# Layer 0 attention: scores in two row groups of 64 rows in place of a block-diagonal key matrix

## The chip, the cores and the metric

The kernel runs on one core of a Trainium2 chip. The metric is the device time of one execution in microseconds (us). The profile of one execution gives the start and length of every instruction on every engine. TensorE (PE in the profile) multiplies matrices: a weight load (LDWEIGHTS, the separate row PEld) puts a stationary operand into the array, then a MATMUL streams a moving operand past it into PSUM, which has eight banks here called `ps[:, b]`. VectorE (DVE), ScalarE (ACT) and GpSimd (POOL) do the elementwise work, SyncE (SP) issues most DMAs. Engines wait for each other by semaphores.

## The reference

A tower of two layers over 64 sequences of 15 tokens, 256 wide: patch embedding, layer 0 attention, layer 0 mixture of experts, layer 1 attention with quantised keys and values, layer 1 quantised feed-forward. All is fp32 but the last stage. The change touches layer 0 attention alone, which is

```
qkv = inputs @ W_qkv                      # 32 query heads, 16 key/value heads, 64 wide
k, v = repeat(k, 2), repeat(v, 2)         # two query heads share one KV head
scores = einsum('bhqd,bhkd->bhqk', q, k) / sqrt(64) + alibi bias, causal mask
out = softmax(scores) @ v                 # then out @ W_out, added to h
```

## The kernel before

The 960 tokens are held transposed, model dimension in the partitions. Four sequences of 15 form a group of 60 tokens (`GRP`), and there are 16 groups in two halves `c` of 8 (`GC`). The heads are walked in 8 pairs of KV heads (`NPAIR`): pair `i` has two KV heads of 64 rows, so a pair fills the 128 partitions, KV head `r` in rows 64`r` to 64`r`+63. Each KV head serves two query heads (`h`).

For a pair and a half, `project_qk` (L441) makes keys and both queries of 480 tokens in three PSUM banks; ACT's `copy_qk` takes them to SBUF (keys L823, queries L828). `scores` multiplies, for each of the 8 groups `g`, the queries of that group (128 rows by 120 columns: two query heads of 60 tokens) with the keys. The keys of both heads lie in the same 128 rows, so `kB` holds them as a block diagonal: in the rows of head `r` only the columns of head `r` are filled, the others are zero, and a matmul has 120 moving columns, 60 for each KV head. The zeros are set once by GpSimd (`keys_zeroed`, L1445). The first four groups go to bank 2, the others to bank 3 (L451), each bank with its own signal on `s_done`.

VectorE adds the mask (L1058, one instruction for each bank) into `sc`, takes the maximum (L1063), subtracts it (L1065); ACT takes the exponential (L841); VectorE sums (L1070) and inverts (L1072); GpSimd multiplies (`normalise`, L1454). PE transposes the probabilities (`turn_probs`, L473), ACT copies them (L837), PE weighs the values (`weigh_values`, L484), ACT copies the result (L862), PE projects it (`project_out`, L498), and VectorE adds it to `h` (L1092). `values` (L461) makes the values of a pair, copied by ACT (L851) and VectorE (L1082).

Each engine runs its own list, written out by hand: pair 0 is peeled off, pairs 1 to 7 are a loop on each engine. On PE a pass of the loop is: `project_qk(i, 0)`, `turn_probs` of the half before, `scores(i, 0)`, `project_out` and `weigh_values` of the pair before, `values(i)`, `project_qk(i, 1)`, `turn_probs`, `scores(i, 1)`, `project_out`, `weigh_values`. So between the scores of a half and the transposes of its probabilities PE has about half a pass of other work. After the loop PE finishes the last half, and nothing else is left to run while it waits for that softmax.

Elsewhere, for comparison: layer 1's `scores1` (L716) uses groups of 32 rows and outputs of 64 partitions; the experts' `down` (L618) runs over 704 rows in five pieces of 128 and one of 64; the router (L543) has only 8 moving columns.

Of the kernel before, what the change touches and what calls it, by code (L numbers as in the profile page):

```python
# [9 lines left out]
ALU = mybir.AluOpType  # L10
ACT = mybir.ActivationFunctionType
# [6 lines left out]
NC = 2  # L18
TC = T // NC
GRP = 4 * S  # L20
# [28 lines left out]
def build(nc, a, out):  # L49

    ctx = ExitStack()
    with ctx:
# [3 lines left out]
        def sem(name):  # L56
            return ctx.enter_context(nc.semaphore(name))
# [16 lines left out]
        def cut(n0, n):  # L74
            return arena[:, n0:n0 + n]
# [9 lines left out]
        ln_sq = cut(V_AT + 1920, 1920).rearrange("p (c k t) -> p c k t", c=NC, k=DK)  # L85

        qT = cut(QT_AT, 1920).rearrange("p (g h q) -> p g h q", g=NG, h=2)
        kB = cut(KT_AT, 960).rearrange("p (g r k) -> p g r k", g=GC, r=2)
        pT = cut(PT_AT, 960).rearrange("p (g q) -> p g q", g=GC)
        vB = cut(V_AT, 2048).rearrange("p (g d) -> p g d", g=NG)  # L90
        oT = cut(OT_AT, 1920).rearrange("p (h t) -> p h t", h=2)
# [102 lines left out]
        wqkv_in, wout_in, expert_in = sem("wqkv_in"), sem("wout_in"), sem("expert_in")  # L194
        out_done = sem("out_done")
        ones_set, hn_zeroed, blocks_zeroed = sem("ones_set"), sem("hn_zeroed"), sem("blocks_zeroed")
        keys_zeroed = sem("keys_zeroed")
        tok_done, h_added = sem("tok_done"), sem("h_added")
        ln_mean, ln_xc_set, ln_sq_set = sem("ln_mean"), sem("ln_xc_set"), sem("ln_sq_set")
        ln_var, ln_sd_set, ln_rs_set, hn_set = sem("ln_var"), sem("ln_sd_set"), sem("ln_rs_set"), sem("hn_set")  # L200
# [43 lines left out]
        def bank(b, n=TC):  # L244
            return ps[:, b, 0:n]
# [159 lines left out]
        def _(pe):  # L405
# [38 lines left out]

            def scores(i, c, first):
                pe.wait_ge(qk_copied, 6 * i + 3 * c + 3)
                for b in range(2):
                    if not (first and c == 0):
                        pe.wait_ge(s_masked, 4 * i + 2 * c - 1 + b)
                    for g in range(4):  # L450
                        mm = pe.matmul(ps[0:2 * GRP, 2 + b, g * 120:(g + 1) * 120],  # L451
                                       qT[:, c * GC + 4 * b + g, :, :].rearrange("p h q -> p (h q)"),
                                       kB[:, 4 * b + g, :, :].rearrange("p r k -> p (r k)"), start=True, stop=True)
                    mm.then_inc(s_done, 1)

            def values(i):
                for vb in range(2):
# [347 lines left out]
        def _(act):  # L805
# [8 lines left out]
            def copy_qk(i, c, first, banks):  # L814
                for n in range(3):
                    act.wait_ge(qk_done, 6 * i + 3 * c + n + 1)
                    if n == 0:
                        if first and c == 0:
                            act.wait_ge(keys_zeroed, 1)
                        else:  # L820
                            act.wait_ge(s_done, 4 * i + 2 * c)
                        for r in range(2):
                            ins = act.activation(kB[HD0 * r:HD0 * (r + 1), :, r, :],  # L823
                                                 ps[HD0 * r:HD0 * (r + 1), banks[n], 0:TC]
                                                 .rearrange("p (g k) -> p g k", g=GC), ACT.Copy)
                        ins.then_inc(qk_copied, 1)
                    else:
                        act.activation(qT[:, c * GC:(c + 1) * GC, n - 1, :],  # L828
                                       bank(banks[n]).rearrange("p (g q) -> p g q", g=GC), ACT.Copy,
                                       scale=HD0 ** -0.5).then_inc(qk_copied, 1)  # L830
# [194 lines left out]
        def _(dve):  # L1025
# [23 lines left out]
            def mask_and_max(i, c, first):  # L1049
                n = 2 * i + c  # L1050
                if first:
                    dve.wait_ge(mask0_in, 16)
                    dve.wait_ge(blocks_zeroed, 2)
                else:
                    dve.wait_ge(t_done, 2 * n - 2)
                for b in range(2):
                    dve.wait_ge(s_done, 2 * n + b + 1)
                    dve.tensor_tensor(  # L1058
                        sc[0:120, c, 4 * b:4 * b + 4, :, 0:GRP],
                        ps[0:120, 2 + b, 0:TC].rearrange("p (g r k) -> p g r k", g=4, r=2),  # L1060
                        mask0[0:120, i, :, :].unsqueeze(1).broadcast_to([120, 4, 2, GRP]), ALU.add).then_inc(s_masked, 1)
                dve.wait_ge(s_masked, 2 * n + 2)
                dve.tensor_reduce(stat0[0:120, c, 0, :], rows(c), AX.X, ALU.max).then_inc(s_max, 1)  # L1063
                dve.wait_ge(s_max, n + 1)
                dve.tensor_tensor(rows(c), rows(c), stat(c, 0), ALU.subtract).then_inc(s_less, 1)  # L1065
# [375 lines left out]
        @block.gpsimd  # L1441
        def _(pool):
            pool.memset(ones[:, :], 1.0).then_inc(ones_set, 1)
            pool.wait_ge(tok_done, DK * NC)
            pool.memset(kB, 0.0).then_inc(keys_zeroed, 1)  # L1445
            pool.wait_ge(hn_set, 2)
            pool.memset(vB, 0.0).then_inc(blocks_zeroed, 1)
            pool.memset(sc[:, :, :, :, GRP:GP], 0.0).then_inc(blocks_zeroed, 1)

            def normalise(i, c):  # L1450
                n = 2 * i + c
                pool.wait_ge(rec_done, n + 1)
                part = sc[0:120, c, :, :, 0:GRP].rearrange("p g r k -> p (g r) k")
                pool.tensor_tensor(part, part, stat0[0:120, c, 2, :].unsqueeze(2).broadcast_to([120, 2 * GC, GRP]),  # L1454
                                   ALU.mult).then_inc(prob_set, 1)

            with pool.Fori(0, NPAIR) as i:
                normalise(i, 0)
                normalise(i, 1)

            def load_rows(t):
                pool.indirect_dma_start(
                    out=x_in_sb[:, t % 2, :], out_offset=None, in_=hs,
                    in_offset=bass.IndirectOffsetOnAxis(ap=row_in[:, t:t + 1], axis=0)).then_inc(x_loaded[t % 2], 16)

            def store_rows(t):
                pool.wait_ge(y_copied, t + 1)
                pool.indirect_dma_start(  # L1470
                    out=ys, out_offset=bass.IndirectOffsetOnAxis(ap=row_out[:, t:t + 1], axis=0),
                    in_=y_sb[:, t % 2, :], in_offset=None).then_inc(y_stored[t % 2], 16)

            pool.wait_ge(rows_stored, 16)
            pool.wait_ge(rows_in_set, 1)
            load_rows(0)
            load_rows(1)
            pool.wait_ge(rows_out_set, 1)
            for t in range(2, NSLOT):
                pool.wait_ge(x_turned, t - 1)  # L1480
                load_rows(t)
                store_rows(t - 2)
            store_rows(NSLOT - 2)
            store_rows(NSLOT - 1)


            pool.wait_ge(down_done, NSLOT)
            pool.memset(q1[:, :, :, GRP:GP], 0.0).then_inc(lay_zeroed, 1)
            pool.memset(v1B, 0.0).then_inc(lay_zeroed, 1)
            pool.memset(sc1_rows[0][:, :, :, GRP:GP], 0.0).then_inc(lay_zeroed, 1)  # L1490
            pool.wait_ge(w_max, 2)
            pool.partition_all_reduce(q_stat[:, 2:4], q_stat[:, 0:2], P, RMAX).then_inc(w_all, 1)
            pool.wait_ge(hn_set, 6)
            pool.memset(sc1_rows[1][:, :, :, GRP:GP], 0.0).then_inc(late_zeroed, 1)

            def normalise1(u):
                pool.wait_ge(rec1_done, u + 1)
                part = sc1_rows[u // 2][:, u % 2, :, 0:GRP]
                pool.tensor_tensor(part, part, stat1[:, u, 2, :].unsqueeze(2).broadcast_to([P, 2 * NH1, GRP]),
                                   ALU.mult).then_inc(prob1_set, 1)  # L1500

            def subtract_max1(u):
                pool.wait_ge(s1_max, u + 1)
                part = sc1_rows[u // 2][:, u % 2, :, 0:GRP]
                pool.tensor_tensor(part, part, stat1[:, u, 0, :].unsqueeze(2).broadcast_to([P, 2 * NH1, GRP]),
                                   ALU.subtract).then_inc(s1_less_pool, 1)

            subtract_max1(1)
            normalise1(0)
            subtract_max1(2)  # L1510
            normalise1(1)
            normalise1(2)

            for c in range(NC):
                pool.wait_ge(ln_xc_set, 2 * 3 + c + 1)
                for m in range(DK):
                    part = h[:, m, c * TC:(c + 1) * TC]
                    pool.tensor_scalar(part, part, b_down[:, m:m + 1], None, ALU.add).then_inc(h_biased, 1)
            pool.wait_ge(x_range, 5)
            pool.partition_all_reduce(q_stat[:, 24:26], q_stat[:, 8:10], P, RMAX).then_inc(x_all, 1)  # L1520
            pool.wait_ge(hid_range, 2)
            pool.partition_all_reduce(q_stat[:, 48:50], q_stat[:, 10:12], P, RMAX).then_inc(hid_all, 1)
# [102 lines left out]
```

## Time and profile before

| | |
|---|---|
| median of 3 runs | 687.06 us (684.81 to 688.79) |
| the profiled execution, first to last instruction | 687.0 us |
| PE busy | 612.2 us, 89% |
| VectorE busy | 306.4 us, 45% |
| ScalarE busy | 220.9 us, 32% |
| GpSimd busy | 104.0 us, 15% |

Busy times are sums over instructions; for PE, matmuls overlap in the pipeline, so that a row of n matmuls is shorter than n times one, and the pitch from one start to the next is what counts. An fp32 matmul stands in the trace as two records of LDWEIGHTS and two of MATMUL.

### The profile page before, as it was taken

The page shows a single profiled execution, that of the slowest core. Times are in us where ns is not written, and L with a number is a line of the kernel's source. Part 1 is how long each engine was busy: PE and PEld are TensorE (multiplying, and loading weights), DVE is VectorE, ACT ScalarE, POOL GpSimd, SP SyncE. Part 2 cuts the span into 40 slices and gives each one's busy share as a digit, 9 for nine tenths or more (in the row PEclk, how much of TensorE's full clock was granted, in tenths as well). Part 3 has the DMA queues.
Part 4 walks back from the last instruction along what each step waited for, and adds up shares of the span by engine and source line. Part 5 has one row for each costly group of instructions (what it writes and reads, how often), then busy time and mean ns, then how long its engine had stood idle before and what let it go on. Part 6 is the DMA issues. An engine that isn't in the chain of part 4 may idle for free.

```text
span 687.0 us, 9425 instructions
## 1 busy us (share of the span) xinstructions
PE 612.2 (89%) x3430; PEld 425.1 (62%) x3431; DVE 306.4 (45%) x499; ACT 220.9 (32%) x375; POOL 104.0 (15%) x84
## 2 busy tenths in 40 slices
PE   9999999999999998799999899999988996489425
PEld 5776566676666664796666566666656755376201
DVE  0354445454444642541222122222124679964696
ACT  0335443344443432402212112221220253355334
POOL 0112111121111110001222112222212003413000
PEclk9999999999999999959999999999999998699567
DMA  8121404133141300013000000000006100000001
GB/s 301 53 85 77 141 35 176 31 145 106 70 176 31 145 15 13 15 43 93 31 31 28 18 31 31 31 31 31 23 16 178 83 1 1 1 2 1 1 0 57
DMA packets 11696, 40.80 MB, mean 59 GB/s; under 512 B 2138, under 2 KB 5906, under 8 KB 10394
## 3 DMA queue, kind: packets, MB, share of 16 engines
q1 hardware_dynamic: 9561, 34.72, 14.6%
q0 software_dynamic: 2112, 5.77, 2.8%
q8 instruction: 16, 0.26, 0.2%
q14 instruction: 7, 0.05, 0.0%
HBM read 35.63 MB, written 4.85 MB: 59 GB/s over the span
## 4 chain that ended last, share of the span: by engine, by line
PE 42%; issue 38%; DVE 9%; DMA 4%; POOL 4%; ACT 2%; SPq 0%; POOLq 0%; DVEq 0%
PE ps L588 13%; PE ps L618 10%; PE ps L267 3%; POOL arena L1454 2%; DMA arena<-hs,row_in 2%; PE ps L686 2%; PE ps L603 2%; PE ps L416 1%; DVE experts L1278 1%; PE ps L251 1%; PE ps L498 1%; PE ps L259 1%; DMA arena<-x_patches_dram 1%; PE ps L771 1%; PE ps L275 1%
## 5 line engine op out<-in xcount | busy, mean ns | idle before, releaser
L588 PE MATMUL ps<-experts,arena 128*128 x352 | 113.5, 466 | 1.1 <-ACT arena L903 1.1
L588 PEld LDWEIGHTS ps<-experts,arena 128*128 128x128 f32 x352 | 63.5, 190 | 36.3 <-issue 8.2
L441 PE MATMUL ps<-hn,arena 128*128 128x480 f32 x192 | 83.3, 576 | 1.7 <-ACT arena L823 0.7
L618 PE MATMUL ps<-experts,arena 128*128 (+1 forms) x264 | 66.8, 395 | 6.2 <-issue 5.3
L1058 DVE TENSOR_TENSOR arena<-ps,arena 120x480 f32<-120x480 f32 x32 | 21.0, 658 | 91.1 <-PE ps L451 90.5
L618 PEld LDWEIGHTS ps<-experts,arena 128*128 128x128 f32 (+1 forms) x264 | 46.6, 189 | 22.9 <-issue 18.2
L441 PEld LDWEIGHTS ps<-hn,arena 128*128 128x128 f32 x192 | 34.2, 190 | 40.2 <-issue 25.8
L1454 POOL TENSOR_TENSOR arena<-arena,stat 120x960 f32<-120x960 f32 x16 | 28.8, 1797 | 196.8 <-DVE stat L1072 196.8
L498 PE MATMUL ps<-arena 128*128 128x480 f32 x128 | 56.0, 581 | 1.0 <-ACT arena L862 0.7
L908 ACT ACTIVATE arena<-ps 128x352 f32<-128x352 f32 x44 | 20.4, 463 | 105.2 <-PE ps L588 105.2
L267 PE MATMUL ps<-mean_w 128*128 128x128 f32 x318 | 49.2, 320 | 1.1 <-DVE eps L1027 1.1
L267 PEld LDWEIGHTS ps<-mean_w 128*128 128x128 f32 x318 | 46.6, 232 | 3.3 <-issue 2.5
L1470 POOL DMA_INDIRECT ys<-arena,row_out x22 | 21.7, 987 | 158.6 <-DVE arena L1221 158.6
L1221 DVE TENSOR_SCALAR arena<-ps,slot_gate 128x256 f32<-128x256 f32 x22 | 10.6, 484 | 71.9 <-PE ps L618 71.9
L1210 DVE TENSOR_TENSOR arena<-ps,arena 128x352 f32<-128x352 f32 x44 | 23.1, 525 | 39.3 <-PE ps L588 39.3
L498 PEld LDWEIGHTS ps<-arena 128*128 128x128 f32 x128 | 23.7, 196 | 22.6 <-issue 21.8
L841 ACT ACTIVATE arena<-arena 120x960 f32<-120x960 f32 x16 | 16.1, 1004 | 63.7 <-DVE arena L1065 63.7
L484 PEld LDWEIGHTS ps<-arena 128*128 128x128 f32 x256 | 31.0, 192 | 6.4 <-issue 6.4
L903 ACT ACTIVATE arena<-ps 128x256 f32<-128x256 f32 x22 | 8.4, 383 | 72.5 <-PE ps L582 72.5
L451 PE MATMUL ps<-arena 128*120 128x120 f32 x256 | 30.9, 274 | 0.7 <-ACT arena L828 0.7
L484 PE MATMUL ps<-arena 128*128 128x120 f32 x256 | 31.1, 275 | 0.0
L1214 DVE COPY arena<-ps 128x128 f32<-128x128 f32 x22 | 6.4, 292 | 54.9 <-PE ps L603 54.7
(201 smaller groups left out, 884.3 us busy)
## 6 DMA issues: line engine op xcount, KB each, us to landing
experts<-experts_dram SPq DMA_DIRECT2D x8, 2176.0 KB, 8.5
arena<-w_qkv_dram SPq DMA_DIRECT2D x8, 512.0 KB, 3.6
arena<-w_out_dram SPq DMA_DIRECT2D x8, 256.0 KB, 2.6
arena<-ys SPq DMA_DIRECT2D x4, 480.0 KB, 6.8
experts<-w_up_dram SPq DMA_DIRECT2D x1, 1024.0 KB, 10.6
experts<-w_down_dram SPq DMA_DIRECT2D x1, 1024.0 KB, 12.5
arena<-x_patches_dram SPq DMA_DIRECT2D x2, 480.0 KB, 5.5
arena<-x_patches_dram SPq DMA_DIRECT2D x1, 960.0 KB, 9.5
```

Of the source, the lines that this page charges most:

```text
L267: pe.matmul(bank(b, P), mean_w[:, :], mean_w[:, :], start=True, stop=True)
L441: mm = pe.matmul(bank(banks[n]), w_qkv[:, k, col:col + P], hn[:, k, c * GC:(c + 1) * GC, 0:GRP], start=(k == 0), stop=(k == DK - 1))
L451: mm = pe.matmul(ps[0:2 * GRP, 2 + b, g * 120:(g + 1) * 120], qT[:, c * GC + 4 * b + g, :, :].rearrange("p h q -> p (h q)"), kB[:, 4 * b + ...
L484: mm = pe.matmul(ps[:, 6 + b, g * 120:(g + 1) * 120], vB[:, c * GC + 4 * b + g, :], pT[:, 4 * b + g, :], start=True, stop=True)
L498: mm = pe.matmul(bank(m if last else 4 + m), w_out[:, k, m * P:(m + 1) * P], oT[:, k, c * TC:(c + 1) * TC], start=(k == 0), stop=(k == 1))
L588: mm = pe.matmul(bank(j, FH), x_T[:, b, k, :], experts[:, e, k * 2 * F + j * FH:k * 2 * F + (j + 1) * FH], start=(k == 0), stop=(k == DK - 1))
L618: mm = pe.matmul(bank(6, D), hid_T[0:n, b, f, :], experts[0:n, e, W2_AT + f * D:W2_AT + (f + 1) * D], start=(f == 0), stop=(f == 5))
L908: act.activation(hid[:, b, j * FH:(j + 1) * FH], bank(j, FH), ACT.Gelu).then_inc(gelu_done, 1)
L1058: dve.tensor_tensor(sc[0:120, c, 4 * b:4 * b + 4, :, 0:GRP], ps[0:120, 2 + b, 0:TC].rearrange("p (g r k) -> p g r k", g=4, r=2), mask0[0:1 ...
L1210: dve.tensor_tensor(part, bank(2 + j, FH), part, ALU.mult).then_inc(hid_set, 1)
L1454: pool.tensor_tensor(part, part, stat0[0:120, c, 2, :].unsqueeze(2).broadcast_to([120, 2 * GC, GRP]), ALU.mult).then_inc(prob_set, 1)
L1470: pool.indirect_dma_start(out=ys, out_offset=bass.IndirectOffsetOnAxis(ap=row_out[:, t:t + 1], axis=0), in_=y_sb[:, t % 2, :], in_offset=N ...
```

## The change

The keys of both heads are copied as they are into `kT` (128 rows by 480). A score matmul now takes 64 rows of queries and keys, those of KV head `r`, and 60 moving columns. There are 16 matmuls in a call in place of 8, alternating between the row groups; head 0 writes bank 2 and head 1 writes bank 3 for all eight groups. Both banks are signalled by their last matmul, that is at the end of the call. The mask add of each bank covers one head of eight groups in place of both heads of four. The memset of the key block and its semaphore are gone, and the two half copies of the keys are one.

```
-        kB = cut(KT_AT, 960).rearrange("p (g r k) -> p g r k", g=GC, r=2)
+        kT = cut(KT_AT, 480).rearrange("p (g k) -> p g k", g=GC)
...
-                for b in range(2):
-                    if not (first and c == 0):
-                        pe.wait_ge(s_masked, 4 * i + 2 * c - 1 + b)
-                    for g in range(4):
-                        mm = pe.matmul(ps[0:2 * GRP, 2 + b, g * 120:(g + 1) * 120],
-                                       qT[:, c * GC + 4 * b + g, :, :].rearrange("p h q -> p (h q)"),
-                                       kB[:, 4 * b + g, :, :].rearrange("p r k -> p (r k)"), start=True, stop=True)
-                    mm.then_inc(s_done, 1)
+                if not (first and c == 0):
+                    pe.wait_ge(s_masked, 4 * i + 2 * c)
+                for g in range(GC):
+                    for r in range(2):
+                        d0 = HD0 * r
+                        mm = pe.matmul(ps[0:2 * GRP, 2 + r, g * GRP:(g + 1) * GRP],
+                                       qT[d0:d0 + HD0, c * GC + g, :, :].rearrange("p h q -> p (h q)"),
+                                       kT[d0:d0 + HD0, g, :], start=True, stop=True)
+                        if g == GC - 1:
+                            mm.then_inc(s_done, 1)
...
-                        if first and c == 0:
-                            act.wait_ge(keys_zeroed, 1)
-                        else:
+                        if not (first and c == 0):
                             act.wait_ge(s_done, 4 * i + 2 * c)
-                        for r in range(2):
-                            ins = act.activation(kB[HD0 * r:HD0 * (r + 1), :, r, :],
-                                                 ps[HD0 * r:HD0 * (r + 1), banks[n], 0:TC]
-                                                 .rearrange("p (g k) -> p g k", g=GC), ACT.Copy)
-                        ins.then_inc(qk_copied, 1)
+                        act.activation(kT[:, :, :], bank(banks[n]).rearrange("p (g k) -> p g k", g=GC),
+                                       ACT.Copy).then_inc(qk_copied, 1)
...
-                for b in range(2):
-                    dve.wait_ge(s_done, 2 * n + b + 1)
+                for r in range(2):
+                    dve.wait_ge(s_done, 2 * n + r + 1)
                     dve.tensor_tensor(
-                        sc[0:120, c, 4 * b:4 * b + 4, :, 0:GRP],
-                        ps[0:120, 2 + b, 0:TC].rearrange("p (g r k) -> p g r k", g=4, r=2),
-                        mask0[0:120, i, :, :].unsqueeze(1).broadcast_to([120, 4, 2, GRP]), ALU.add).then_inc(s_masked, 1)
+                        sc[0:120, c, :, r, 0:GRP],
+                        ps[0:120, 2 + r, 0:TC].rearrange("p (g k) -> p g k", g=GC),
+                        mask0[0:120, i, r, :].unsqueeze(1).broadcast_to([120, GC, GRP]), ALU.add).then_inc(s_masked, 1)
...
-            pool.wait_ge(tok_done, DK * NC)
-            pool.memset(kB, 0.0).then_inc(keys_zeroed, 1)
```

## Rows read from the trace of the kernel before

**Rows 1.** The page: busy time, share and instructions of each engine.

```profile
PE 612.2 (89%) x3430; PEld 425.1 (62%) x3431; DVE 306.4 (45%) x499; ACT 220.9 (32%) x375; POOL 104.0 (15%) x84
```

**Rows 2.** Stretches: one pass of the loop; busy by engine, clock, DMA share.

```profile
115.00:144.20 29.20, 29.09 (x153) 19.68 (x152) 13.89 (x20) 12.19 (x22) 3.59 (x2) 1.00 0.29 105
```

**Rows 3.** Timeline of PE, about that pass: start, length, engine, line, records.

```profile
110.36 5.00 PE L441 MATMUL ps<-hn,arena 128*128 128x480 f32 x12
115.20 0.99 PE L473 MATMUL ps<-ident,arena 120*128 120x120 f32 x8
116.11 1.93 PE L451 MATMUL ps<-arena 128*120 128x120 f32 x16
117.88 3.39 PE L498 MATMUL ps<-arena 128*128 128x480 f32 x8
...
132.76 1.93 PE L451 MATMUL ps<-arena 128*120 128x120 f32 x16
```

**Rows 4.** Inside a score call (timeline, then groups), and the router's line (min/median/max).

```profile
116.51 1.00 PE L451 MATMUL ps<-arena 128*120 128x120 f32 x8
...
L451 PE MATMUL ps<-arena 128*120 128x120 f32 x256 | 30.9, 274 | 0.7 <-ACT arena L828 0.7
...
L543 PE MATMUL ps<-router,hn x32: 176/249/250, 282.2 to 285.4; 128*120 128x8 f32 x32
```

**Rows 5.** Timeline of one `scores1` call of layer 1: matmuls and weight loads.

```profile
561.13 1.17 PE L716 MATMUL ps<-experts 32*64 32x120 f32 x64
...
561.13 0.94 PEld L716 LDWEIGHTS ps<-experts 32*64 32x64 f32 x64 [0.70 <-issue]
```

**Rows 6.** Around the 64-row matmuls of one expert tile (timelines, then group).

```profile
325.63 1.67 PE L618 MATMUL ps<-experts,arena 128*128 x7
...
327.14 1.00 PE L618 MATMUL ps<-experts,arena 128*128 x3
...
327.45 0.29 PEld L618 LDWEIGHTS ps<-experts,arena 64*128 64x128 f32 x2 [0.33 <-issue]
...
327.77 0.38 PE L618 MATMUL ps<-experts,arena 64*128 x1
328.08 1.75 PE L588 MATMUL ps<-experts,arena 128*128 x5
...
L618 PEld LDWEIGHTS ps<-experts,arena 64*128 64x128 f32 x44 | 6.5, 184 | 7.3 <-issue 7.3
```

**Rows 7.** Timelines of ACT (key and query copy) and POOL at the start.

```profile
112.26 1.14 ACT L823 ACTIVATE arena<-ps 64x480 f32<-64x480 f32 x2 [1.13 <-PE ps L441]
113.79 0.57 ACT L828 ACTIVATE arena<-ps 128x480 f32<-128x480 f32 x1 [0.39 <-PE ps L441]
...
31.41 1.81 POOL L1447 MEMSET arena<- 128x2048 f32 x1 [11.50 <-DVE hn L296]
```

**Rows 8.** Timeline of DVE: the two mask adds of one score call.

```profile
133.90 0.66 DVE L1058 TENSOR_TENSOR arena<-ps,arena 120x480 f32<-120x480 f32 x1 [5.41 <-PE ps L451]
134.74 0.66 DVE L1058 TENSOR_TENSOR arena<-ps,arena 120x480 f32<-120x480 f32 x1 [0.18 <-PE ps L451]
```

**Rows 9.** Steady pass: normalisation, the transposes' first load, ACT's value copy.

```profile
111.19 1.80 POOL L1454 TENSOR_TENSOR arena<-arena,stat 120x960 f32<-120x960 f32 x1 [14.86 <-DVE stat L1072]
...
114.80 0.14 PEld L473 LDWEIGHTS ps<-ident,arena 120*128 120x128 f32 x1 [0.21 <-issue]
...
124.96 1.54 ACT L851 ACTIVATE arena<-ps 64x256 f32<-64x256 f32 x4 [1.30 <-PE ps L461]
```

**Rows 10.** Pair 1: normalisation, PE behind the key copy, the transposes' first load.

```profile
54.69 1.80 POOL L1454 TENSOR_TENSOR arena<-arena,stat 120x960 f32<-120x960 f32 x1 [8.45 <-DVE stat L1072]
...
55.13 1.88 PE L441 MATMUL ps<-hn,arena 128*128 128x480 f32 x4 [0.75 <-ACT arena L823]
...
56.73 0.87 PEld L473 LDWEIGHTS ps<-ident,arena 120*128 120x128 f32 x8 [0.50 <-issue]
```

**Rows 11.** The end of the loop: PE behind the last normalisation.

```profile
258.93 1.04 PE L473 MATMUL ps<-ident,arena 120*128 120x120 f32 x8 [2.50 <-POOL arena L1454]
```

More of the change, by code:

```diff
@@ L196, in build @@
         ones_set, hn_zeroed, blocks_zeroed = sem("ones_set"), sem("hn_zeroed"), sem("blocks_zeroed")
-        keys_zeroed = sem("keys_zeroed")
         tok_done, h_added = sem("tok_done"), sem("h_added")
```

## The prediction

> **What bounds the kernel.** The page comes first: TensorE (PE) is busy 89% of the span, VectorE, the next but its own weight loads, 45% [rows 1]. The table by stretches then gives the stage that the diff touches: in one 29.20 us pass of the attention loop PE is busy 29.09 us at a granted clock of 1.00, the upper of its two levels, 2.4 GHz [rows 2]. So a microsecond put on PE's queue in the loop is a microsecond on the kernel, and one taken from ScalarE (ACT), VectorE (DVE) or GpSimd (POOL) counts only at the loop's two ends. PE's timeline of a pass [rows 3] shows the order: transposes of the probabilities (L473), scores (L451), output projection (L498). The loop has 7 passes; with the peeled pair there are 16 score calls.
>
> **What paces a score call.** Each fp32 matmul stands in the trace as two records, each with its own weight load, so a call of 8 matmuls is x16 [rows 3]. In the middle of a call 8 records take 1.00 us and one alone 0.27, so the pitch is (1.00 - 0.27) / 7 = 0.105 us [rows 4]. The question is whether the 120 moving columns or the 120 weight columns set this. The router's matmul has the same 120 weight columns and only 8 moving ones: 32 records start between 282.2 and 285.4, a pitch of 3.2 / 31 = 0.103 us [rows 4]. Fifteen times fewer moving columns gain nothing: the weight load is the pace, and the stream hides behind it. This decides the forecast, because the change halves the columns that don't matter. The number of 120-column loads doubles, from 16 to 32 a call; half of them go to each row group.
>
> **Can the two groups load at once?** Layer 0 has no row groups now, but layer 1's scores use four of 32 rows. There 64 loads of 64 weight columns take 0.94 us, 0.015 us each [rows 5]. At the pace above 64 columns would take 0.105 x 64 / 120 = 0.056 us; so nearly four loads run together, and the two column halves they alternate between can explain a factor of two at most. Row groups do load side by side. I carry that over to groups of 64 rows, the main assumption. If so, each group needs 16 x 0.105 = 1.68 us for its loads, exactly what a call needs now. There is no gain on PE at best.
>
> **What the switch costs.** The experts' last matmuls have 64 rows and stand between 128-row ones [rows 6]. The first 64-row load starts 0.31 us after the last full record (327.14 to 327.45), and the next full record starts 0.31 us after the second 64-row record (327.77 to 328.08), where full records in a run keep (1.67 - 0.38) / 6 = 0.215: 0.095 more each way for the change of row count. The next load has nothing to hide behind, 0.11 more (the two 64-row loads end 0.29 after the first began, one takes 0.18) [rows 6]. Going in, a score call pays this already: the transposes end their stream at 115.20 + 0.99 - 0.17 = 116.02, and 0.09 later, at 116.11, the scores start anyway, held by the query copy [rows 3]. Coming out, it doesn't: the last score record starts at 116.11 + 1.93 - 0.27 = 117.77, L498 at 117.88, 0.11 later. After: last load, stream of 60 columns (0.05), change 0.09, exposed load 0.11. So a call goes from 1.68 + 0.11 = 1.79 to 1.68 + 0.25 = 1.93: +0.14, if the groups run free of each other. If group 1 may start only behind group 0's first two loads, it trails by 2 x 0.105: +0.35. No row tells which; I take +0.25.
>
> On the overlap of load and stream rule and row differ. [rows 6] show the second 64-row load 0.11 us after the first, while the first matmul's stream ends only at 327.77. The Trainium skill ("TensorE: Matmul & The Clock Gate", section "The mechanism") says that a weight load overlaps running matmuls only when its row group differs. By that, load and stream alternate in a group, 16 x (0.105 + 0.05) = 2.48 us, a call would cost 1.05 us more and the kernel would come to about 705. The trace disagrees, so the sum doesn't follow the rule.
>
> **The other edits.** The K copy becomes one ACTIVATE of 128x480 (0.57 us, as L828) for two of 64x480 (1.14 us) [rows 7]; ACT loses 9 us over 16 calls. No one waits for it in a steady pass: the twelve L441 records across that wait keep (5.00 - 0.57) / 11 = 0.403 us without a gap [rows 3]. The dropped memset of the key block lies at the start, in front of a POOL wait of 11.5 us [rows 7]: nothing. The PE waits on `s_masked` ask for masks done half a pass earlier: nothing. The mask adds keep their 120x480 size; their new stride I price at nothing, covered by DVE's 5.4 us of idle in front [rows 8]; without that cover it adds to the delay of the next paragraph.
>
> The masks start later, though. Now the first half of a call is signalled at its middle (mask at 133.90) and the second at 134.74, 1.98 us into the call that starts at 132.76, done at 135.40 [rows 3, 8]. After the change both banks finish together at the end, so both adds (1.38 us) stand behind it: done about 3.35 to 3.5 us into the call instead of 2.64, so +0.7 to +0.85; I take 0.75. Behind the masks queue max, subtract, ACT's exponential, sums, and POOL's normalisation, for which the transposes wait. In a steady pass POOL ends at 111.19 + 1.80 = 112.99, and the first transpose load stands at 114.80, placed there by PE's own order [rows 9]. POOL's signal takes 0.24 us to reach PE (56.49 to 56.73, [rows 10]), so 1.57 us are free: hidden. ACT's value copy has 1.30 us of idle before it [rows 9]; a later exponential and output copy fit too.
>
> It is not hidden twice. In pair 1 the chain is short of cover: the transposes' load at 56.73 already stands on POOL's end [rows 10], so the delay goes through: +0.75. (The K copy there, which PE waits for until 55.13, loses 0.57 of the same 0.75 and is not the later of the two.) At the end PE waits openly 2.5 us for the last normalisation [rows 11]: +0.75, which takes the place of the last call's own +0.25, as pair 1's does of the second call's.
>
> **Sum.** 13 steady calls x 0.25 = 3.25; first call 0.25; pair 1 0.75; tail 0.75: +5.0 us. The profiled execution's span is 687.0 us, as the median of the runs (687.06; they spread from 684.8 to 688.8). Forecast 692.0, +0.7%. With +0.14 a call the sum is 1.8 + 0.14 + 0.7 + 0.7 = 3.3 (690.3); with +0.35 it is 4.6 + 0.35 + 1.7 = 6.6 (693.6). With the spread of the runs, the likeliest case's own range is 688.5 to 695.5. About 0.5%, 3.4 us, is what a measurement here can tell from nothing.
>
> **Rivals.**
> *Loads in turn.* If 64-row groups don't load side by side, a call has 32 x 0.105 = 3.36 us of loads: 1.68 + 0.2 more. 13 x 1.9 + 1.9 + 2.4 + 2.4 = 31: 718. For it: the side-by-side rows are of 32 rows and 64 columns only. Against it: nothing in those rows binds it to the size. Half overlapped, +0.84 a call, would be 706; load and stream in turn within each group, 705. Chance 0.09 for the full case, 0.04 for those between.
>
> *A real gain.* If a 64-row group loaded and streamed in half the time (0.05 us a record), the loads of a call would shrink by 0.84, to -0.6 net; 13 x -0.6, -0.6 for the first call and about -0.1 at each end give -8.6: 678. It decides if a load in a group takes less than 0.105 - 0.25 / 16 = 0.09. Against it: the 64-row loads of [rows 6] are 0.11 apart for 128 columns, no faster than full ones. For it: layer 1's 0.94 us is hardly more than four groups need at full pace (16 x 0.056 = 0.90), though the last load's own length lies in it. Chance 0.05. The Trainium skill ("TensorEngine Tiling (Array Packing)", section "Theoretical Speedup") gives up to 2x where a dimension is 64 or less, which would be this case; no row shows it for a call paced by loads.
>
> *The softmax chain becomes the bound.* If the masks' delay is over 1.57 us, say by slower strided adds, each 0.5 us beyond it costs 7 x 0.5 = 3.5: 695.5. Chance 0.03.
>
> *Nothing changes.* The low end of the likeliest case: if the way out costs 0.1 a call, the sum is 3 or less.
>
> **Chances.** Likeliest 0.79, of which 0.23 lies within 0.5% (up to 690.5) and 0.56 above; loads in turn 0.13, gain 0.05, chain 0.03. So faster 0.05, same 0.23, slower 0.72. The range 688.5 to 702 leaves out the loads in turn (0.13), the gain (0.05) and the low edge (0.02).
>
> **What would show it.** Right: the middle of a score call takes about 1.7 us for 32 records, L498 starts 0.14 to 0.35 later after the call's start than now, a pass is 29.5 to 29.9 us, the first mask starts as the call ends, L473 in pair 1 near 57.8. Wrong: a call of 3.4 us (loads in turn) or 0.9 us (loads faster in a group), a gap before L473 in steady passes (chain), or a clock under 1.00 in the loop.

## The result and the profile after

The changed kernel takes 692.19 us (median of 12 runs, 688.63 to 694.75), the kernel before 687.6 beside it (12 runs, 684.69 to 691.36). The ratio is 1.0058, 95% interval 1.0033 to 1.0082: slower by 4.0 us by this ratio, with 2.3 to 5.6 in the interval (the medians lie 4.6 apart). The forecast was 692.0 and a slower kernel.

The two profiled executions don't show this in their spans: both are 687.0 us. They have to be compared by stages. The timeline of PE in the changed kernel, over one pass of the loop (scores L451, projection L499, transposes L474):

```profile
111.88 5.00 PE L440 MATMUL ps<-hn,arena 128*128 128x480 f32 x12
116.72 0.99 PE L474 MATMUL ps<-ident,arena 120*128 120x120 f32 x8
117.63 1.89 PE L451 MATMUL ps<-arena 64*120 64x60 f32 x32
119.45 3.49 PE L499 MATMUL ps<-arena 128*128 128x480 f32 x8
122.78 1.94 PE L485 MATMUL ps<-arena 128*128 128x120 f32 x16
...
134.45 1.89 PE L451 MATMUL ps<-arena 64*120 64x60 f32 x32
...
141.37 3.79 PE L440 MATMUL ps<-hn,arena 128*128 128x480 f32 x9
```

The projection's first weight loads (row PEld), in the changed kernel and in the kernel before, and two more points of PE in the kernel before, the line behind that projection and the start of the next pass:

```profile
119.45 0.30 PEld L499 LDWEIGHTS ps<-arena 128*128 128x128 f32 x2
```

```profile
117.78 0.30 PEld L498 LDWEIGHTS ps<-arena 128*128 128x128 f32 x2
...
121.11 1.94 PE L484 MATMUL ps<-arena 128*128 128x120 f32 x16
...
139.54 5.00 PE L441 MATMUL ps<-hn,arena 128*128 128x480 f32 x12
```

A call has 32 records now, and from its first record to the projection's first it takes 119.45 - 117.63 = 1.82 us, for 117.88 - 116.11 = 1.77 with 16 records [rows 3]. Twice the weight loads in the same time: the row groups do load side by side. The projection behind it, from its first record to the next line, takes 122.78 - 119.45 = 3.33 for 121.11 - 117.88 = 3.23 before: its first load is exposed, since it starts together with the first record (119.45), where before it started 0.10 ahead of it (117.78). With about 0.01 at the way in, a call costs 0.155 us more. A pass, from one `project_qk` to the next, is 141.37 - 111.88 = 29.49 us; before, the same two points were 139.54 - 110.36 = 29.18 apart.

The two ends of the loop, in the changed kernel (PE, then DVE), and last the score calls of PE in the kernel before that they are compared with (the second call, pair 1's first, the last):

```profile
47.38 1.89 PE L451 MATMUL ps<-arena 64*120 64x60 f32 x32
...
57.67 1.04 PE L474 MATMUL ps<-ident,arena 120*128 120x120 f32 x8 [0.32 <-POOL arena L1448]
58.63 1.89 PE L451 MATMUL ps<-arena 64*120 64x60 f32 x32
...
252.44 1.89 PE L451 MATMUL ps<-arena 64*120 64x60 f32 x32
...
262.41 1.04 PE L474 MATMUL ps<-ident,arena 120*128 120x120 f32 x8 [2.88 <-POOL arena L1448]
```

```profile
136.37 1.22 DVE L1054 TENSOR_TENSOR arena<-ps,arena 120x480 f32<-120x480 f32 x2 [6.22 <-PE ps L451]
```

```profile
47.17 1.85 PE L451 MATMUL ps<-arena 128*120 128x120 f32 x16
...
57.75 1.93 PE L451 MATMUL ps<-arena 128*120 128x120 f32 x16
...
249.48 1.93 PE L451 MATMUL ps<-arena 128*120 128x120 f32 x16
```

The mask adds now start when the call has ended (136.37, the projection began at 136.27) and are done 137.59 - 134.45 = 3.14 us after the call's start, 2.64 before [rows 3, 8]. Hidden in a pass, this shows at both ends: PE now waits 0.32 us for POOL in pair 1, where it did not, and 2.88 us for 2.50 at the end [rows 11]. From the second call to pair 1's first it is 58.63 - 47.38 = 11.25 us, before 57.75 - 47.17 = 10.58; from the last call to the last transposes 262.41 - 252.44 = 9.97, before 258.93 - 249.48 = 9.45.

So the stage, first score call to last transposes, is 3.5 us longer: 13 steady calls 2.1, the first 0.24, pair 1 0.67, the end 0.52. Why the spans are equal all the same is in what follows. Columns: stretch, its length, busy of PE, PEld, DVE, ACT, POOL, granted clock, DMA share, GB/s. First the kernel before, then the changed one:

```profile
258.90:275.00 16.10, 15.07 (x55) 8.72 (x56) 4.24 (x6) 4.54 (x7) 0.00 (x0) 0.89 0.06 14
```

```profile
258.90:275.00 16.10, 12.22 (x51) 7.22 (x50) 4.28 (x8) 4.79 (x9) 1.80 (x1) 1.00 0.09 25
```

In the profiled execution of before the clock is at its lower level for part of this stretch (0.89 on average), in that of the changed kernel it is not (1.00); from 300 to 330 us it is 0.87 and 0.96. The projection after the last transposes alone took 4.98 us there and 3.46 here. By the experts' first transposes (312.77 and 313.01 us) all but 0.24 us of the 3.5 is made up. Nothing of the change lies behind the last transposes, so by these rows it is the clock of the two executions that evens their spans; the one of the changed kernel, 688.79 us, is the second fastest of its twelve runs. That the clock evens out over twelve runs each is assumed here, not shown.

### The profile page after: what moved, and what is told of

It is laid out like the page before. It is cut to its first block, busy times and chain, and to the rows that moved or that the text cites. A ratio compares the mean times of both kernels' runs of the same rounds, so it can differ in the third digit from the quotient of the medians.

```text
span 687.0 us, 9919 instructions
## 1 busy us (share of the span) xinstructions
PE 609.8 (89%) x3686; PEld 422.9 (62%) x3687; DVE 304.9 (44%) x499; ACT 210.1 (31%) x359; POOL 103.1 (15%) x83
## 4 chain that ended last, share of the span: by engine, by line
issue 41%; PE 40%; DVE 8%; DMA 4%; POOL 4%; ACT 2%; POOLq 0%; SPq 0%; DVEq 0%
PE ps L589 13%; PE ps L619 10%; DMA arena<-hs,row_in 3%; POOL arena L1448 2%; PE ps L687 2%; PE ps L604 2%; PE ps L266 2%; DVE experts L1274 1%; PE ps L250 1%; DMA arena<-ys 1%; PE ps L800 1%; PE ps L258 1%; PE ps L499 1%; PE ps L772 1%; DVE arena L1312 1%
## 5 line engine op out<-in xcount | busy, mean ns | idle before, releaser
L1054 DVE TENSOR_TENSOR arena<-ps,arena 120x480 f32<-120x480 f32 x32 | 19.5, 652 | 100.0 <-PE ps L451 100.0
L499 PE MATMUL ps<-arena 128*128 128x480 f32 x128 | 55.8, 579 | 1.0 <-ACT arena L858 0.7
L266 PE MATMUL ps<-mean_w 128*128 128x128 f32 x318 | 47.1, 310 | 1.1 <-DVE eps L1023 1.1
L266 PEld LDWEIGHTS ps<-mean_w 128*128 128x128 f32 x318 | 44.4, 222 | 3.3 <-issue 2.5
L499 PEld LDWEIGHTS ps<-arena 128*128 128x128 f32 x128 | 23.0, 189 | 22.7 <-issue 20.9
L451 PE MATMUL ps<-arena 64*120 64x60 f32 x512 | 30.3, 268 | 0.7 <-ACT arena L824 0.7
L451 PEld LDWEIGHTS ps<-arena 64*120 64x120 f32 x512 | 28.1, 181 | 3.7 <-issue 2.3
```

Source lines behind the costliest of these rows:

```text
L266: pe.matmul(bank(b, P), mean_w[:, :], mean_w[:, :], start=True, stop=True)
L451: mm = pe.matmul(ps[0:2 * GRP, 2 + r, g * GRP:(g + 1) * GRP], qT[d0:d0 + HD0, c * GC + g, :, :].rearrange("p h q -> p (h q)"), kT[d0:d0 + ...
L499: mm = pe.matmul(bank(m if last else 4 + m), w_out[:, k, m * P:(m + 1) * P], oT[:, k, c * TC:(c + 1) * TC], start=(k == 0), stop=(k == 1))
L1054: dve.tensor_tensor(sc[0:120, c, :, r, 0:GRP], ps[0:120, 2 + r, 0:TC].rearrange("p (g k) -> p g k", g=GC), mask0[0:120, i, r, :].unsqueeze ...
```

## The experiments

The theory is that of the prediction: a call is paced by its 120-column weight loads, the groups load side by side, and the excess is the way out of the row groups, plus the later masks at the two ends. The main rival for the changed kernel's 1.82 us was a **stream theory**: moving columns pace the matmuls, the groups run one after the other, and 32 records of half the length take the time of 16. Both give the same time for a call, so the first three runs part them.

**Half of the moving columns, in the kernel before.**

```
-                        mm = pe.matmul(ps[0:2 * GRP, 2 + b, g * 120:(g + 1) * 120],
+                        mm = pe.matmul(ps[0:2 * GRP, 2 + b, g * 120:g * 120 + GRP],
...
-                                       kB[:, 4 * b + g, :, :].rearrange("p r k -> p (r k)"), start=True, stop=True)
+                                       kB[:, 4 * b + g, 0, :], start=True, stop=True)
```

> The kernel before, but each score matmul takes only the first 60 of its 120 moving columns (the scores of KV head 1 are left out, stale values stand in their place). Load theory: the 120-column weight loads pace a call, so from the first score record to the first record of L498 it stays at 1.77 us and the kernel at about 687. Stream theory (the rival: moving columns pace the matmuls, and in the changed kernel the two row groups run one after the other, each record in half the time): the call falls to about 0.9 us and the kernel by 13 us to about 674.

687.19 us in one run. PE's timeline:

```profile
115.88 1.88 PE L451 MATMUL ps<-arena 128*120 128x60 f32 x16
117.60 3.44 PE L498 MATMUL ps<-arena 128*128 128x480 f32 x8
120.88 1.94 PE L484 MATMUL ps<-arena 128*128 128x120 f32 x16
```

117.60 - 115.88 = 1.72 us a call for 1.77. Half of the moving columns are worth 0.05 at the call's end, and the projection behind it gives that back: from the call's first record to the line behind the projection it is 120.88 - 115.88 = 5.00 us, before 121.11 - 116.11 = 5.00. The stream theory falls.

**One head alone, in the changed kernel.**

```
-                    for r in range(2):
-                        d0 = HD0 * r
...
+                    mm = pe.matmul(ps[0:2 * GRP, 2, g * GRP:(g + 1) * GRP],
+                                   qT[0:HD0, c * GC + g, :, :].rearrange("p h q -> p (h q)"),
+                                   kT[0:HD0, g, :], start=True, stop=True)
+                mm.then_inc(s_done, 2)
```

> The changed kernel without the matmuls of KV head 1 (its scores are left out, stale values stand in their place). Load theory: one group alone needs its 16 loads of 0.105, so the call is as long as with two groups, 1.6 to 1.7 us from first to last record, and the kernel stays near 690. Stream theory: half of the records, half of the time, 0.8 us a call, and the kernel falls by 13 us to about 677.

693.28 us in one run:

```profile
117.55 1.89 PE L449 MATMUL ps<-arena 64*120 64x60 f32 x16
119.36 3.49 PE L496 MATMUL ps<-arena 128*128 128x480 f32 x8
```

16 records in 1.81 us from their start to the projection; with head 1 it was 32 in 1.82. Next to the first group the second costs nothing.

**The heads in turn.**

```
-                for g in range(GC):
-                    for r in range(2):
+                for r in range(2):
+                    for g in range(GC):
```

> The changed kernel with the two loops swapped: all eight matmuls of KV head 0, then all eight of head 1. Load theory: a group loads side by side with the other only while its loads stand near in PE's order; with 16 records of one group ahead, the loads come in turn, 32 x 0.105 = 3.4 us a call in place of 1.63, and the kernel is near 691 + 16 x 1.7 = 718. If PE reaches far enough ahead, the call stays near 1.7. Stream theory: order doesn't matter, 1.63 us a call and 690.

726.47 us in one run. PE's timeline: a call with its projection, and the projection of the next call; then three cuts of the first call (beginning, middle and end):

```profile
98.13 3.20 PE L451 MATMUL ps<-arena 64*120 64x60 f32 x32
101.25 3.49 PE L499 MATMUL ps<-arena 128*128 128x480 f32 x8
...
119.38 5.18 PE L499 MATMUL ps<-arena 128*128 128x480 f32 x8
```

```profile
98.28 1.21 PE L451 MATMUL ps<-arena 64*120 64x60 f32 x10
...
99.43 0.74 PE L451 MATMUL ps<-arena 64*120 64x60 f32 x9
...
100.11 1.10 PE L451 MATMUL ps<-arena 64*120 64x60 f32 x9
```

The call takes 101.25 - 98.13 = 3.12 us, between 1.82 and the 3.4 expected. The cuts show where the difference comes from. At both ends the records keep (1.21 - 0.27) / 9 = 0.104 and (1.10 - 0.27) / 8 = 0.104 us, one group at a time; in the middle, where head 0 ends and head 1 begins, it is (0.74 - 0.27) / 8 = 0.06: there the last loads of one group and the first of the other run together. So PE reaches a few records ahead, not sixteen, and the changed kernel's alternation of heads is what makes its groups run side by side. The calls alone, 1.30 us longer than the changed kernel's, would make 692.2 + 16 x 1.30 = 713. What is beyond that is the clock (last section): six of the loop's fourteen projections took 5.1 to 5.2 us in place of 3.49, 10 us in all, and the work behind the two calls of pair 0 took another 4 longer than in the changed kernel.

**Four tiles.** If loads are the pace, the way to gain is to make them narrower. Each score matmul is split by query head too:

```
-                    for r in range(2):
+                    for h2, r in ((0, 0), (0, 1), (1, 0), (1, 1)):
                         d0 = HD0 * r
-                        mm = pe.matmul(ps[0:2 * GRP, 2 + r, g * GRP:(g + 1) * GRP],
-                                       qT[d0:d0 + HD0, c * GC + g, :, :].rearrange("p h q -> p (h q)"),
+                        mm = pe.matmul(ps[GP * h2:GP * h2 + GRP, 2 + r, g * GRP:(g + 1) * GRP],
+                                       qT[d0:d0 + HD0, c * GC + g, h2, :],
                                        kT[d0:d0 + HD0, g, :], start=True, stop=True)
...
```

The rest follows the rows: mask, softmax, transposes and value weighing on 124 rows, the mask padded to 64 rows for a query head, `pT` with 128 columns for a group, and a `nop` in front of the call that takes its waits.

> The changed kernel with each score matmul split once more, by query head: 60 weight columns and 60 moving columns, query head 0 to output partitions 0 to 59 and head 1 to 64 to 123, so four tiles of 64 by 64; softmax, transposes and value weighing run on 124 rows in place of 120, with the same number of instructions. Load theory: a load of 60 columns takes 0.053 us, and if the two column halves of a row group load side by side as well, a call's 16 loads for each tile take 0.85 us: 0.8 less a call, 13 less in all, near 678. If the column halves of one row group load in turn, 32 x 0.053 = 1.7: no gain, near 691. Stream theory: 64 records of 60 columns in turn, 3.3 us a call, near 718.

680.79 us (6 runs, 679.51 to 682.22), kernel before 688.56 beside it (11 runs): ratio 0.9901, interval 0.9873 to 0.9929. It is faster than both kernels.

```profile
106.93 5.00 PE L441 MATMUL ps<-hn,arena 128*128 128x480 f32 x12
111.77 1.01 PE L476 MATMUL ps<-ident,arena 124*128 124x124 f32 x8
112.78 1.10 PE L453 MATMUL ps<-arena 64*60 64x60 f32 x64
113.81 3.49 PE L501 MATMUL ps<-arena 128*128 128x480 f32 x8
...
135.04 5.00 PE L441 MATMUL ps<-hn,arena 128*128 128x480 f32 x12
```

64 records in 113.81 - 112.78 = 1.03 us, 0.79 less than the changed kernel's call; 0.1 is lost again in front of the call, where the transposes have 1.01 us to themselves for 0.91. A pass is 135.04 - 106.93 = 28.11 us, 1.38 less than the changed kernel's: 0.69 a call for the 0.8 expected. In turn, 64 loads of 0.053 us would take 3.4: the four tiles work side by side.

**Column halves without row groups, in the kernel before.** Are the narrow loads alone enough?

```
-                        mm = pe.matmul(ps[0:2 * GRP, 2 + b, g * 120:(g + 1) * 120],
-                                       qT[:, c * GC + 4 * b + g, :, :].rearrange("p h q -> p (h q)"),
+                        for h2 in range(2):
+                            mm = pe.matmul(ps[GP * h2:GP * h2 + GRP, 2 + b, g * 120:(g + 1) * 120],
+                                           qT[:, c * GC + 4 * b + g, h2, :],
...
```

> The kernel before with its block diagonal of 128 rows and 120 moving columns, but each score matmul split by query head into two of 60 weight columns, to output partitions 0 to 59 and 64 to 123; softmax and transposes on 124 rows. A load is now 0.053 us, but the stream of 120 columns stays about 0.1. Load theory: with halved loads the stream is the next limit, so that a call stays at 1.6 to 1.75 us, and the kernel near 687 to 689: rows and columns have to be halved both to gain. If loads alone set the pace and the stream were free, the call falls to about 0.9 us and the kernel to about 675.

689.01 us in one run, the kernel before 689.04 beside it; one run each can't tell less than a few microseconds, so the trace counts. PE over a pass, then what the weight loads show in a cut of 0.04 us (117.48 to 117.52) in the middle of the call:

```profile
111.40 5.00 PE L441 MATMUL ps<-hn,arena 128*128 128x480 f32 x12
...
117.19 1.86 PE L452 MATMUL ps<-arena 128*60 128x120 f32 x32
118.97 3.49 PE L499 MATMUL ps<-arena 128*128 128x480 f32 x8
...
140.89 5.00 PE L441 MATMUL ps<-hn,arena 128*128 128x480 f32 x12
```

```profile
117.44 0.14 PEld L452 LDWEIGHTS ps<-arena 128*60 128x60 f32 x2
```

118.97 - 117.19 = 1.78 us a call. The rival reading, that the two column halves load in turn (32 x 0.053 = 1.7), falls by the cut: two loads lie together in 0.14 us, where one alone lasts 0.13. So with loads of 60 columns the stream of 120 is the limit; with a stream of 60 the loads of 120 are. Each half alone ends at the same time, both together at 1.03. The pass is 140.89 - 111.40 = 29.49 us, as long as the changed kernel's: these calls keep all 128 rows and pay the same way out, so that it is the price of another tile shape, not of a row count.

**The later masks alone, in the kernel before.**

```
-                for b in range(2):
...
-                    for g in range(4):
+                for g in range(4):
+                    for b in range(2):
...
-                    mm.then_inc(s_done, 1)
+                        if g == 3:
+                            mm.then_inc(s_done, 1)
```

> The kernel before, with its block diagonal and its 120 moving columns, but the matmuls of the two banks alternate, so that both banks are signalled at the end of a call, as in the changed kernel. If the later masks cost only where the softmax is not covered: passes of the loop stay at 29.18 us, pair 1's score call starts about 0.6 us later than in the kernel before (58.3 for 57.70), the last transposes follow the last score call 0.4 to 0.5 us later, about 1.1 us in all, 688. If the later masks held up every pass, each pass would be longer by up to 0.7 us and the kernel by 5.

691.39 us in one run, 689.04 for the kernel before; too near for one run each, so the trace counts:

```profile
47.97 1.84 PE L451 MATMUL ps<-arena 128*120 128x120 f32 x16
...
56.37 1.88 PE L441 MATMUL ps<-hn,arena 128*128 128x480 f32 x4 [1.14 <-ACT arena L824]
...
58.99 1.20 PE L451 MATMUL ps<-arena 128*120 128x120 f32 x9
...
250.72 1.93 PE L451 MATMUL ps<-arena 128*120 128x120 f32 x16
...
260.53 1.86 PE L474 MATMUL ps<-ident,arena 120*128 120x120 f32 x8 [2.86 <-POOL arena L1455]
```

The mask adds of the last call:

```profile
252.49 1.22 DVE L1059 TENSOR_TENSOR arena<-ps,arena 120x480 f32<-120x480 f32 x2 [6.04 <-PE ps L451]
```

Second call to pair 1's: 58.99 - 47.97 = 11.02, 0.44 more than before; last call to last transposes 260.53 - 250.72 = 9.81, 0.36 more. Passes stay at 29.18. So 0.8 us in all, less than the 1.1 expected, at the two places expected and nowhere else. In pair 1 it is the key copy that passes the delay on here, since it is still two instructions (1.14 us of wait for it, 0.75 before [rows 10]). The adds start 252.49 - 250.72 = 1.77 us into the call; in the changed kernel it is 136.37 - 134.45 = 1.92.

**One more way out and back.** A matmul of 128 rows in the middle of each call, in the changed kernel and in the kernel before:

```
+                    if g == GC // 2:
+                        pe.matmul(ps[:, 1, 480:512], mean_w[:, :], mean_w[:, 0:32], start=True, stop=True)
```

> The changed kernel with one matmul of 128 rows (128 weight columns, 32 moving ones, result unused) in the middle of each score call. If leaving and entering the 64-row groups costs about 0.1 us each way plus a load that nothing hides: the call, from its first record to the first of the projection, grows from 1.82 by 0.5 to 0.6 us, to about 2.35, and the kernel by 8 to 9. If the change of row count were free, it grows by the two records' 0.22 us alone, to 2.05.

> The kernel before with the same added matmul in the middle of each score call: no change of row count, so the call grows by its two records, 0.22 us, from 1.77 to 1.99, and the kernel by 3.5 to about 691. What the added matmul costs more in the changed kernel than here is the price of one more way out of the row groups and back.

700.19 and 692.32 us, one run each. The changed kernel, then the kernel before:

```profile
120.40 1.05 PE L453 MATMUL ps<-arena 64*120 64x60 f32 x16
121.38 0.41 PE L450 MATMUL ps<-mean_w 128*128 128x32 f32 x2
...
122.70 1.48 PE L501 MATMUL ps<-arena 128*128 128x480 f32 x3
```

```profile
117.97 1.09 PE L453 MATMUL ps<-arena 128*120 128x120 f32 x8
118.91 0.31 PE L451 MATMUL ps<-mean_w 128*128 128x32 f32 x2
...
119.97 2.59 PE L500 MATMUL ps<-arena 128*128 128x480 f32 x6
```

The call grows to 122.70 - 120.40 = 2.30, by 0.48, where the kernel before grows to 119.97 - 117.97 = 2.00, by 0.23. The added work is the same; 0.25 us is the price of leaving the row groups once and coming back, over 16 calls 4 us of the 7.9 between the two runs. The other 4 are there without the added matmul: they are what separates the two kernels anyway (3.5 us in the stage, 4.0 by the runs).

## Why the prediction was right, and which term was off

**Loads are the pace, no gain on PE at best: shown.** Fewer moving columns change nothing (5.00 us to the end of the projection with half of them and with all), and one group takes what two take (1.81 and 1.82). That 64-row groups load side by side, the main assumption, is shown by the same pair, and the rival of loads in turn by swapping two loops: it holds as soon as the heads don't alternate, though with 3.12 us a call it is milder than 3.4.

**The way out: the mechanism right, the size taken too high.** Of the two bounds, +0.14 with groups that run free and +0.35 with a group that trails, I took +0.25 because no row told them apart. Measured are 0.05 + 0.10 + 0.01, by the passes (29.49 - 29.18) / 2 = 0.155: the groups run free. That term was 3.25 us for 13 calls and is 2.1. One of the signs set beforehand didn't come: L498 starts 0.05 later after the call's start, not 0.14 to 0.35, because the exposed load shows behind its first record. And the prediction put the price on the change of row count; column halves with all 128 rows pay the same 0.155. The added matmul prices one more way out and back at 0.25.

**The later masks: right in kind and place, too large.** 0.75 was taken at each end; 0.67 and 0.52 came. The two adds stand back to back in 1.22 us, not 1.38, and begin 1.92 us into the call. With the masks alone moved, the ends show 0.44 and 0.36; what is left at the end, 0.16, is that the adds start 0.15 later into the changed kernel's call (1.92 for 1.77). In steady passes nothing waits, as the margin of 1.57 us said.

**The sum.** The terms gave 5.0; the stage shows 3.5, which is near the prediction's own sum for free groups (3.3). The runs give 4.0, from 2.3 to 5.6. So the forecast of 692.0 lies nearer to the median of 692.19 than its terms deserve: its sum is 1.0 to 1.5 too large, and its base, 687.0, is 0.6 below the median that the kernel before had in these runs. That the two errors nearly cancel is luck.

**The real gain as a rival** needed a faster load inside a 64-row group. It isn't: one group alone keeps the old time. The speedup of up to 2x that the Trainium skill ("TensorEngine Tiling (Array Packing)", section "Theoretical Speedup") gives for a dimension of 64 or less came neither from rows alone (1.82 us a call) nor from columns alone (1.78); only both together gained, 1.77 / 1.03 = 1.7 times. And the rule of the Trainium skill ("TensorE: Matmul & The Clock Gate", section "The mechanism") that a load overlaps running matmuls only when its row group differs, taken as it stands, doesn't hold here: one head alone would take 16 x (0.105 + 0.05) = 2.48 us by it, and took 1.81.

## What to carry to other kernels

Before splitting a small matmul ask which side sets its pitch, and read it from a row with the same weight columns and few moving ones, or the other way round. Row groups save nothing where the weight load is the pace, since each group still loads all its columns; split the weight columns too, and alternate the tiles matmul by matmul. Count the change of tile shape once for every block of tiles (here 0.155 us, for row groups and for column halves alike), and look where a signal moves from the middle of a block to its end.

## What the runs showed of the hardware

With the heads in turn the granted clock fell in the steady loop, where it is 1.00 in the traces of all the other kernels here. It fell behind score calls: six of the loop's fourteen projections, of eight records each, took 5.1 to 5.2 us, the other eight 3.49. One such place, the call first and then its projection in two stretches (columns as above):

```profile
116.20:119.40 3.20, 3.20 (x35) 3.08 (x33) 0.66 (x1) 0.83 (x2) 0.00 (x0) 1.00 0.59 164
119.40:121.40 2.00, 2.00 (x5) 0.87 (x5) 1.84 (x3) 0.00 (x0) 0.00 (x0) 0.66 0.00 0
121.40:123.40 2.00, 2.00 (x4) 0.95 (x3) 1.69 (x2) 0.84 (x1) 0.00 (x0) 0.50 0.00 0
```

The call runs at the upper level (1.00). Right behind it the clock is at the lower level for part of one stretch (0.66) and all of the next (0.50), though PE is busy without a gap in all three. What it did just before the clock fell was a call of 3.1 us with one group of 64 rows at a time, but for the seam in its middle. With one head alone, whose calls have one group too but take 1.81 us, the loop kept its 29.5 us passes. So in this kernel a PE that the trace shows as always busy did not keep the upper level. Why six of these calls were followed by the fall and eight were not, and what in them brings it about, no run here shows.
